# Criss-cross attention: a projection block cut into pieces between the energies, and the scaling of the probabilities moved to VectorE

## What was changed

Block 0 of the next batch is cut into its 36 matmuls, which TensorE runs between the energies (six before the first group, one or two between the rows and columns of each group); its values' copies and the splits of block 1 move among the energies' own. Block 1 takes the place that block 0 had, six blocks (2 to 7) with two chunks of exponentials behind each follow, and block 8 stands before the turning of the sums, block 9 behind it; blocks 10 and 11 follow chunks 1 and 5 of the turning. VectorE scales rows and columns, up to four chunks ahead, and GpSimd neither; ScalarE keeps the second half of each chunk's columns. Waits for the banks of the attention before are made bank by bank, as are the waits for the last turned chunks. The x that batch 0's sums start from is loaded in twelve single loads behind blocks 3 to 14, where the twelve stood behind block 2. The last batch gets 24 narrow matmuls of no use before the turning of its sums.

```diff
...
     AHEAD = SLOTS - 1
-    EXP_FIRST, EXP_LAST = 1, 7
-    NORM_FIRST = 9
+    EXP_FIRST, EXP_LAST = 2, 7
+    SUMS_FIRST = 8
+    NORM_FIRST = 10
     PASS_FIRST = 12
     PER_CT = (NB - PASS_FIRST) // CT
     GAP = 2 * NU // PER_CT
     HELD = NB - PER_CT
+    EXPS = NCH // (EXP_LAST - EXP_FIRST + 1)
+    BUSY_FROM = NCH - 3
+    BUSY_SUMS, BUSY_NARROW, BUSY_JOIN, BUSY_ROWS, BUSY_COLS = 24, 24, 16, 1, 2
+    BUSY_UNITS = 16
+    NORM_AT = (1, 5)
+    V_STEPS = 3 * KT
+    STEPS = 3 * V_STEPS
+    SPLIT_AT, V0_AT, V1_AT = 8, 7, 18
     YR = 2 * R
     NY = H // YR
     KQ_PIECES = 10
-    BUSY_FROM = NCH - 3
-    BUSY_SUMS, BUSY_JOIN, BUSY_ROWS, BUSY_COLS = 24, 16, 1, 2
-    BUSY_UNITS = 16
     assert H == W and NB * BP == H * W and UNITS % SLOTS == 0 and PASS_FIRST + PER_CT * CT == NB
     assert 6 * RW <= (HALF - 1) * R * P and 3 * KT * BP == HALF * R * P and CT % 2 == 0 and NCH == 12 and NG % 2 == 0 and HELD % KQ_PIECES == 0
...
             for n in range(NB):
                 load_next_x(n)
                 store_values(n)
-                if n == 2:
+                if n == 3:
                     sp.wait_ge(lo_split, 2)
-                    for r in range(NY):
-                        load_y(0, 0, r)
+                if 3 <= n < 3 + NY:
+                    load_y(0, 0, n - 3)
             for b in range(B):
                 more = b + 1 < B
...
             pe.wait_ge(hi_split, 2)
             pe.wait_ge(lo_split, 2)
+            def block_steps(n, first, last):
+                p = slot(n)
+                for j in range(first, last):
+                    t, i = divmod(j, V_STEPS)
+                    k, term = divmod(i, 3)
+                    if j == 0:
+                        pe.wait_ge(x_hi_done, n + 1)
+                        pe.wait_ge(x_lo_done, n + 1)
+                    if t < 2:
+                        if i == 0:
+                            pe.wait_ge(v_kept[t], n)
+                        v, w = ((x_hi, w_hi), (x_hi, w_lo), (x_lo, w_hi))[term]
+                        mm = nc.tensor.matmul(ps[:, V_BANK + t, 0:C], v[p][:, k, t * P:(t + 1) * P], w[:, k, :],
+                                              start=(i == 0), stop=(i == V_STEPS - 1))
+                        if i == V_STEPS - 1:
+                            mm.then_inc(v_mm[t], 1)
+                    else:
+                        if i == 0:
+                            pe.wait_ge(kq_kept, max(n - 1, 0))
+                        w, v = ((kq_hi, x_hi), (kq_hi, x_lo), (kq_lo, x_hi))[term]
+                        mm = nc.tensor.matmul(ps[:, KQ_BANK + n % 2, 0:BP], w[:, k, :], v[p][:, k, :],
+                                              start=(i == 0), stop=(i == V_STEPS - 1))
+                        if i == V_STEPS - 1:
+                            mm.then_inc(kq_mm, 1)
             def block(n):
...
+                block_steps(n, 0, STEPS)
+            def steps_by(g):
+                done = V_STEPS + 4 * V_STEPS * g // NG
+                return done // 2 if done < 4 * V_STEPS else done - 2 * V_STEPS
             def energies(b):
-                pe.wait_ge(att_kept, b * UNITS)
+                if b + 1 < B:
+                    block_steps((b + 1) * NB, 0, steps_by(0))
                 pe.wait_ge(kq_kept, (b + 1) * NB)
                 if b:
                     pe.wait_ge(kq_loaded, b * KQ_PIECES * 16)
...
                     p, at = g % 2, b * NG + g
                     pe.wait_ge(k_rows_laid, at + 1)
                     pe.wait_ge(e_row_kept, max(at - 1, 0))
+                    if b and g < 2:
+                        pe.wait_ge(att_kept, b * UNITS - 3 + g)
                     for r in range(R):
                         mm = nc.tensor.matmul(ps[0:W, ROW_BANK + p, r * W:(r + 1) * W], kq[:, g * R + r, :],
                                               k_rows(p)[:, r * W:(r + 1) * W], start=True, stop=True)
                     mm.then_inc(e_row_mm, 1)
+                    if b + 1 < B:
+                        block_steps((b + 1) * NB, steps_by(g), steps_by(g + 1))
                     pe.wait_ge(k_cols_laid[p], at // 2 + 1)
                     pe.wait_ge(q_cols_laid, at + 1)
                     pe.wait_ge(e_col_kept, max(at - 1, 0))
+                    if b and g < 2:
+                        pe.wait_ge(att_kept, b * UNITS - 1 + g)
                     for r in range(R):
                         mm = nc.tensor.matmul(ps[0:H, COL_BANK + p, r * H:(r + 1) * H],
                                               q_cols(p)[:, r * H:(r + 1) * H],
...
                                           a[:, u * R + r, :], start=True, stop=True)
                 mm.then_inc(att_mm, 1)
-            def keep_busy(count):
+            def keep_busy(count, width=C):
                 pe.wait_ge(v_kept[0], B * NB)
                 for _ in range(count):
-                    nc.tensor.matmul(ps[:, V_BANK, 0:C], w_hi[:, 0, 0:P], w_hi[:, 0, :], start=True, stop=True)
+                    nc.tensor.matmul(ps[:, V_BANK, 0:width], w_hi[:, 0, 0:P], w_hi[:, 0, 0:width],
+                                     start=True, stop=True)
             for n in range(NB):
                 block(n)
...
                         block((b + 1) * NB + i)
                 energies(b)
-                beside(0)
+                beside(1)
                 pe.wait_ge(max_done, (b + 1) * NG * 2)
                 turn_stats(max_row, max_col)
                 for i in range(EXP_FIRST, EXP_LAST + 1):
                     beside(i)
+                beside(SUMS_FIRST)
                 if alone:
                     pe.wait_ge(sum_done, (b * NCH + BUSY_FROM) * 2)
                     keep_busy(BUSY_SUMS)
+                    keep_busy(BUSY_NARROW, W)
                 pe.wait_ge(sum_done, (b + 1) * NCH * 2)
                 turn_stats(sum_row, sum_col)
-                beside(EXP_LAST + 1)
+                beside(SUMS_FIRST + 1)
                 if alone:
                     keep_busy(BUSY_JOIN)
                 for c in range(NCH):
...
                     turn_col_probs(b, c)
                     if alone:
                         keep_busy(BUSY_COLS)
-                    if c % 4 == 3:
-                        beside(NORM_FIRST + c // 4)
-                for p in range(2):
-                    pe.wait_ge(p_row_kept[p], (b + 1) * NCH)
-                    pe.wait_ge(p_col_kept[p], (b + 1) * NCH)
+                    if c in NORM_AT:
+                        beside(NORM_FIRST + NORM_AT.index(c))
                 for k in range(UNITS):
+                    if k < 2:
+                        pe.wait_ge(p_row_kept[k], (b + 1) * NCH)
+                    elif k < 4:
+                        pe.wait_ge(p_col_kept[k - 2], (b + 1) * NCH)
                     ct, u = divmod(k, 2 * NU)
                     rows, u = divmod(u, NU)
                     for i in blocks_before(k):
...
                 act.wait_ge(kq_mm, had[n] + 1)
                 nc.scalar.activation(x_hi[p], x_in[p], ACT.Copy).then_inc(x_hi_done, 1)
+            def keep_v(n):
+                act.wait_ge(v_mm[0], n + 1)
+                act.wait_ge(v_stored[0], n * 16)
+                nc.scalar.activation(v_out[0][:, :], ps[:, V_BANK, 0:C], ACT.Copy).then_inc(v_kept[0], 1)
+            def keep_kq(n):
...
+                nc.scalar.activation(kq, ps[:, KQ_BANK + n % 2, 0:BP],
+                                     ACT.Identity, bias=bkq[:, 0:1], scale=1.0).then_inc(kq_kept, 1)
             def block(n):
                 b, i = divmod(n, NB)
                 more = n + 1 < B * NB
...
                     split(n + 1)
                 if b and i >= PASS_FIRST and has_next[n] is not None:
                     load_x(act, has_next[n])
...
+                keep_v(n)
+                keep_kq(n)
                 if more and slot(n + 1) == slot(n):
                     split(n + 1)
...
                     act.wait_ge(e_row_mm, b * NG + g + 1)
                     nc.scalar.activation(e_row[:, g * R:(g + 1) * R, :].rearrange("w h v -> w (h v)"),
                                          ps[0:W, ROW_BANK + g % 2, 0:RW], ACT.Copy).then_inc(e_row_kept, 1)
+                    if b + 1 < B and g == SPLIT_AT:
+                        split((b + 1) * NB + 1)
+                    if b + 1 < B and g == V0_AT:
+                        keep_v((b + 1) * NB)
+                if b + 1 < B:
+                    keep_kq((b + 1) * NB)
             def exps(b, c):
                 for j, e in enumerate((e_row, e_col)):
...
                     at = c * CH + p * R
                     nc.scalar.activation(e_row[:, at:at + R, :].rearrange("v h w -> v (h w)"),
                                          ps[0:W, ROW_BANK + p, 0:RW], ACT.Copy).then_inc(p_row_kept[p], 1)
+            def keep_cols(b, c):
+                act.wait_ge(p_col_turned[1], b * NCH + c + 1)
+                at = c * CH + R
+                nc.scalar.activation(e_col[:, at:at + R, :].rearrange("g w h -> g (w h)"),
```

(86 more changed lines are left out.)

## What the kernel has to compute

```python
q = jnp.einsum('oc,bchw->bohw', Wq, x) + bq      # 64 channels
k = jnp.einsum('oc,bchw->bohw', Wk, x) + bk      # 64 channels
v = jnp.einsum('oc,bchw->bohw', Wv, x) + bv      # 512 channels
e_h = jnp.einsum('bchw,bcgw->bhwg', q, k)        # down the column
e_h = jnp.where(eye, -inf, e_h)
e_w = jnp.einsum('bchw,bchv->bhwv', q, k)        # along the row
attn = softmax(concatenate([e_h, e_w], -1), -1)
out_h = jnp.einsum('bcgw,bhwg->bchw', v, attn[..., :H])
out_w = jnp.einsum('bchv,bhwv->bchw', v, attn[..., H:])
return gamma[0] * (out_h + out_w) + x
```

## Baseline

| | |
|---|---|
| time, median of 3 runs | 4008.78 us (4003.8 to 4012.79) |
| time of the profiled execution | 4001.24 us, span 3999.0 us |
| mean granted clock of TensorE | 0.989 |
| TensorE matmul busy | 3881.2 us, 97% |
| VectorE busy | 2086.0 us, 52% |
| ScalarE busy | 1077.2 us, 27% |
| GpSimd busy | 776.1 us, 19% |
| moved by DMA | 967.02 MB, 242 GB/s |

### Profiler output for the unedited kernel

One profiled execution on the slowest core, in us unless ns is written; L12 is line 12 of the kernel. 1 busy time (PEld: TensorE's weight loads), 2 busy tenths in 40 slices (PEclk: granted clock), 3 DMA queues, 4 the chain that ended last, 5 costly groups with the idle time before them and its releaser, 6 DMA issues.

```text
span 3999.0 us, 68547 instructions
## 1 busy us (share of the span) xinstructions
PE 3881.2 (97%) x27564; PEld 3555.9 (89%) x27564; DVE 2086.0 (52%) x3220; ACT 1077.2 (27%) x1731; POOL 776.1 (19%) x588
## 2 busy tenths in 40 slices
PE   7999999999999999999999999999999999999799
PEld 6888999989999899998999889998899989998699
DVE  2247444674446644466444754447544574446644
ACT  2245111441115411153111621126211351114200
POOL 0027000360004400063000720017100270003500
PEclk9999999999999999999999999999999999999899
DMA  6545799758997599965999659996599857997399
GB/s 185 152 120 178 209 306 302 225 182 251 304 296 228 170 263 302 308 222 155 276 311 300 220 147 297 313 278 208 164 308 312 268 178 205 308 302 220 121 306 271
DMA packets 1002373, 967.02 MB, mean 242 GB/s; under 512 B 55760, under 2 KB 820560, under 8 KB 1002064
## 3 DMA queue, kind: packets, MB, share of 16 engines
q1 hardware_dynamic: 913888, 875.09, 74.4%
q10 hardware_dynamic: 88176, 87.57, 7.1%
HBM read 632.92 MB, written 329.52 MB: 241 GB/s over the span
## 4 chain that ended last, share of the span: by engine, by line
PE 93%; DVE 4%; ACT 1%; DMA 1%; POOL 1%; issue 1%; SPq 0%; POOLq 0%; DVEq 0%; ACTq 0%
PE ps L374 40%; PE ps L441 34%; PE ps L382 10%; PE ps L399 3%; PE ps L406 3%; DVE e_col L667 1%; PE ps L449 1%; DVE e_col L675 1%; PE ps L431 1%; DMA ring_a<-values 1%; PE ps L421 1%; POOL e_row L760 0%; POOL e_col L760 0%; ACT ring_a L537 0%; ACT e_row L557 0%
## 5 line engine op out<-in xcount | busy, mean ns | idle before, releaser
L624 DVE COPY v_out<-ps 128x512 f32<-128x512 f32 x288 | 199.0, 691 | 1088.0 <-PE ps L374 926.8
L374 PE MATMUL ps<-w_hi,x_hi 128*128 128x512 f32 x1824 | 736.4, 404 | 15.6 <-DVE x_lo L616 15.6
L374 PE MATMUL ps<-w_hi,x_lo 128*128 128x512 f32 x1824 | 718.3, 394 | 0.0
L374 PE MATMUL ps<-w_lo,x_hi 128*128 128x512 f32 x1824 | 715.3, 392 | 0.0
L518 ACT ACTIVATE v_out<-ps 128x512 f32<-128x512 f32 x288 | 171.5, 595 | 1667.1 <-PE ps L374 1185.3
L687 DVE SCALAR_TENSOR_TENSOR sums<-ps,gamma_bv,sums 128x384 f32<-128x384 f32 x768 | 460.8, 615 | 296.2 <-PE ps L441 293.6
L684 DVE TENSOR_TENSOR sums<-ps,sums 128x384 f32<-128x384 f32 x768 | 419.5, 556 | 283.3 <-PE ps L441 279.1
L739 POOL MEMSET ring_a<- 64x1536 f32 x8 | 11.0, 1372 | 2441.2 <-PE ps L441 2441.0
L441 PE MATMUL ps<-e_row,ring_a 96*128 96x96 f32 x4096 | 478.7, 277 | 4.3 <-DMA ring_a<-values 4.3
L441 PEld LDWEIGHTS ps<-e_row,ring_a 96*128 96x128 f32 x4096 | 472.2, 194 | 5.0 <-DMA ring_a<-values 5.0
L441 PE MATMUL ps<-e_col,ring_a 96*128 96x96 f32 x4096 | 471.1, 274 | 0.0
(11 more groups left out here) (70 smaller groups left out, 5555.7 us busy)
## 6 DMA issues: line engine op xcount, KB each, us to landing
ring_a<-values SPq DMA_DIRECT2D x1024, 192.0 KB, 6.1
values<-v_out SPq DMA_DIRECT2D x576, 256.0 KB, 4.9
sums<-x_dram SPq DMA_DIRECT2D x384, 384.0 KB, 7.5
out_dram<-sums SPq DMA_DIRECT2D x384, 384.0 KB, 5.6
ring_b<-values SPq DMA_DIRECT2D x512, 192.0 KB, 6.2
x_in<-x_dram ACTq DMA_DIRECT2D x167, 512.0 KB, 7.1
x_in<-x_dram SPq DMA_DIRECT2D x61, 512.0 KB, 5.0
ring_a<-x_dram SPq DMA_DIRECT2D x60, 512.0 KB, 5.3
```

The lines of the kernel that those rows point to most:

```text
L374: mm = nc.tensor.matmul(ps[:, V_BANK + t, 0:C], v[p][:, k, at], w[:, k, :], start=(i == 0), stop=(i == 3 * KT - 1))
L624: nc.vector.tensor_copy(v_out[1][:, :], ps[:, V_BANK + 1, 0:C]).then_inc(v_kept[1], 1)
```

## Timing with the edit

New time over old: 0.9845, so faster.

The changed kernel takes 3947.24 us (median of 3939.8 to 3951.38) against 4008.84 us of the kernel before, a ratio of 0.9845 with a 95% interval of 0.9825 to 0.9865: 61.6 us faster. The profiled execution has a span of 3948.7 us.

The account below looks back on a forecast made before the run. TensorE was taken to bound the kernel, so only its idle stretches between batches could be won: 31 + 10 + 10 = 51 us, so 4009 becomes about 3958, range 3930 to 3985.

Parts of the forecast that it names:

- The wait for the last sums: Before the turning of the sums: one more block removes seven of eight waits and slow matmuls; 4.5 us a batch, 31.
- The turning with VectorE scaling all: Turning of the sums: VectorE 33 us, scaling rows and columns, against TensorE's 37; 1 to 2 us a batch, about 10.
- The energies: Energies stage: block 0's pieces fill TensorE's hidden waits while copies run; 1 to 2 us a batch, about 10.
- The sums loaded singly: First batch: loading its sums in single loads was counted as nothing.
- The last batch: Final batch of the kernel: its time stays within 3 us.
- The strongest way to end slower: Scalings of 1.2 us or more on VectorE, turning 41 us, energies stalling 5 us a batch: 4030 us; slower 0.04.

## Looking back

### Why the prediction was right, and where its reasons were not

The forecast was 3958 us in a range of 3930 to 3985; the time is 3947, and the direction holds. The main cause is a pair of parts that work together: block 8 ahead of the turning of the sums, and ScalarE keeping half of the turned columns. With these two alone the kernel before took 3957.28 us, 0.9881 (0.9866 to 0.9895) of its time, 48 of the 62 us. That the forecast sum of 51 us came so near is partly luck: it counted the rows on VectorE as a gain where they cost 23 us, gave ScalarE's copies no price of their own where they win 23 alone, and put the loads of the first stage at nothing where they win 7.

- **The wait for the last sums, forecast at 31 us with the slow matmuls behind it: right in the stage, wrong as a gain of its own.** The wait went (22.8 us of it in eight waits, now none), seven blocks run in 48.50 instead of 52.20 us, and the matmuls behind the turning take 5.50 instead of 7.11 us, 5.3 us a batch or 37 in all. But the order of the blocks alone gave 1.0012 (1.0003 to 1.0022). In its place came the lower of TensorE's two clocks, twice in each batch: in the turning, after waits for VectorE, and at the begin of the attention, at a cost of 6.8 us instead of 1.7. Once ScalarE shared the copies, the same order gave 24 us (3981.33 to 3957.28). The step that failed took the slow matmuls for a property of that one wait; with the wait filled, they came back in the next stretch that had gaps.

- **The turning with VectorE scaling all, forecast as 1 to 2 us a batch won because VectorE's sum of 33 us stays below TensorE's 37: wrong in sign for the scaling.** With the rows given back to GpSimd, and nothing else changed, the kernel took 3920.02 us, 0.9787 (0.9772 to 0.9802), about 23 us less than with VectorE scaling both. The sum was nearly right (VectorE is busy 33.80 of the turning's 41.10 us), and the forecast had even named the pace of the late chunks, 2.2 us on VectorE against 1.35 on TensorE, but still counted a gain. That pace decided it: between two chunks TensorE needs 1.32 us and VectorE 0.48 + 0.87 + 0.87 = 2.2, so the chain of the late chunks runs through VectorE. With GpSimd beside it a column scaling takes 1559 instead of 948 ns on average, but there are half as many, so VectorE is far enough ahead when the last six chunks come. What paid in the turning was a part that the prediction mentioned only as twelve copies less on VectorE: ScalarE's copies, 0.9943 (0.9926 to 0.9960) alone. All parts together left the turning where it was: with three blocks in it, and without the slow matmuls counted above, it takes 42.2 us a batch before and 42.1 after, the mean of seven batches of the profiled executions.

- **The energies, forecast at 1 to 2 us a batch from block 0 in pieces between them: right in size, half right in cause.** From the end of the attention to the end of block 0 the trace gives 42.6 us before and 40.7 after (read there with block 1, whose 6.9 us are taken off), 1.9 a batch, 13 in all. With block 0 put back whole, 0.8 us of it are lost and the time does not change by more than its intervals. The other 1.1 remain with the rest of the change in place; the begin of the energies no longer waits for the last sums of the attention (0.9 us in each of seven batches before, none after, and none with block 0 whole). That fits the waits for its banks, which are now made bank by bank; they were not changed alone.

- **The sums loaded singly, counted as nothing: mis-sized.** They are worth 7.1 us: loaded in one go they hold up the x of a block (10.55 us to land), and the first energies begin at 275.04 instead of 267.97 us.

- **The last batch, forecast within 3 us:** 337.7 before, 340.3 after, 2.6 longer.

- **The strongest way to end slower** needed scalings of 1.2 us on VectorE and stalls in the energies. The scalings take 0.95 us with GpSimd idle, and the energies stall less than before.

The parts add up roughly: 48 for the pair, 13 for the energies, 7 for the first stage, less 23 for the rows on VectorE, are 45. The other 17 lie between the turning of the maxima and the attention. From the kernel with the pair alone to the changed one with GpSimd on the rows, the stretch from the turning of the sums to the attention falls from 40.6 to 38.6 us, 14 in seven batches, and a batch's blocks ahead of it gain 0.4 us, 3 in seven. Of the 2.0 us, 0.9 was a wait ahead of the attention, in the kernel with the pair alone:

```profile
...
PE ps L441 <- ACT e_col L576: 6.3, 7, 1.0
...
```

The changed kernel, which waits there bank by bank, shows no such line. What the rest comes from is not shown: scaling up to four chunks ahead, the blocks behind chunks 1 and 5 and the exponentials in chunks two by two were not tried by themselves.

### What to carry to other kernels

Filling one wait of the engine that bounds the kernel paid here only when the stretch that the filler came from could do without it (nothing alone, 24 us with ScalarE sharing the copies); look at the clock of that stretch too. Compare two engines' work between two handovers, not over the whole stage: 33 us below 37 hid 2.2 us against 1.32. And an engine that slows its neighbour's instructions (948 to 1559 ns) may still be worth using if it takes half of them away.

### What the runs showed of the hardware

The granted clock of TensorE fell to its lower level (1.2 GHz) without any long wait. With block 8 ahead of the turning of the sums and nothing else changed, no single wait in the turning of the second batch was over 1.5 us, and TensorE was busy for 41.29 of 45.30 us; still 13.6 us of each batch, two falls of 6.8, were at the lower level, which costs half of that, 6.8. In the changed kernel's first batch the waits ahead of the fall were 0.7 us at most:

```profile
...
362.00:400.00 38.00, 35.33 (x275) 31.75 (x274) 31.96 (x43) 18.47 (x39) 0.00 (x0) 1.00 0.42 125
400.00:417.00 17.00, 17.00 (x80) 15.90 (x78) 5.14 (x9) 3.41 (x7) 0.00 (x0) 0.50 0.26 81
417.00:440.00 23.00, 23.00 (x166) 21.42 (x166) 10.27 (x16) 4.03 (x6) 0.00 (x0) 1.00 0.52 146
...
```

TensorE shows busy for all of the 17.00 us at a clock of 0.50, which cost 8.5 us; the other batches of that execution, the last aside, lost 0 or 1.7 there. The Trainium skill ("TensorE: Matmul & The Clock Gate", The HAM clock gate) says that the gate follows how busy TensorE has been; the trace agrees in so far as these falls came in or behind stretches with gaps, 35.33 of 38.00 us busy here. But the same stretch of the second batch, 37.72 of 41.10 us busy, kept the clock at 1.00, so the busy share in these rows does not tell when a fall comes, and no run here shows what does. With GpSimd scaling the rows it fell only in the last batch, and the four times lie within 2.2 us of each other (3918.38 to 3920.56), where those of the changed kernel spread over 11.6.
